# Starting a second stage's first gate, norms and weight turns inside the last feed-forward batches

### Which function is being tuned?

```python
x = L0_attn_x
xn = _layernorm(x, axis=-1)
s = _L0_attn_ref(xn, ...)              # state-space scan over 512 tokens, 16 states
g = _silu(_L0_ffn_ref(xn, ...))        # two layers: local attention, then a feed-forward
x = x + s * g                          # the first gate
xn = _layernorm(x, axis=-1)
s = _L1_attn_ref(xn, ...)              # starts with n = _ln(x, ln_g, ln_b), then MLPs on n
g = _silu(_L1_ffn_ref(xn, ...))        # starts with layernorm(x, ln1_w, ln1_b) @ in_proj_w.T
x = x + s * g
```

```python
h = (h - mu) / jnp.sqrt(var + 1e-05) * lg + lb
h = h @ w1 + b1
a, g = jnp.split(h, 2, axis=-1)
h = a * jax.nn.gelu(g, approximate=False)
x = x + h @ w2 + b2
```

### What was edited?

Part of the work that stood between the two stages is put into the feed-forward's last two batches, and the meeting of the engines at its end is gone. On ScalarE the silu of the first quarter stands ahead of batch 6, the copies of the turned weights behind batch 7, and the other three silus behind the two copies of the first turned z. On VectorE and TensorE the last batch has the additional parts marked `second`. The helpers are moved ahead of the loop, the statistics and norm helpers get new names, and the turned weights lie in banks 7 and 1 rather than 0, 1 and 2.

```diff
@@ ScalarE
+            def gate_silu(i):
+                act.wait_ge(f_added.sem, f_added.at((LAYERS - 1) * NB + 2 * i + 1, 1))
+                act.activation(quarter(state, i), quarter(state, i), ACT.Silu).then_inc(gate_silu_done, 1)
+
+            def copy_projections():
+                act.wait_ge(projections_turned, 1)
+                act.activation(inpT, bank[7][:, 0:3 * P], ACT.Copy)
+                act.activation(outpT, bank[1][:, 0:P], ACT.Copy)
+                act.activation(routT, bank[1][:, P:P + EXP], ACT.Copy).then_inc(projections_copied, 1)
...
+                else:
+                    with act.Fori(0, NB - 2) as b:
+                        ffn(b, act.snap(l * NB + b), True)
+                    gate_silu(0)
+                    ffn(NB - 2, it_last - 1, True)
+                    ffn(NB - 1, it_last, False)
+                    copy_projections()
                 if l + 1 < LAYERS:
                     leave(act, "act")
-                else:
-                    meet(act, "act", 4)
...
-            gate_silu(0)
-            act.wait_ge(projections_turned, 1)
-            act.activation(inpT, bank[0][:, 0:3 * P], ACT.Copy)
-            act.activation(outpT, bank[1][:, 0:P], ACT.Copy)
-            act.activation(routT, bank[2][:, 0:EXP], ACT.Copy).then_inc(projections_copied, 1)
-            for i in range(1, QUARTERS):
-                gate_silu(i)
-            act.activation(negmax[:, 0:1], pow_half[:, 0:1], ACT.Gelu)
...
             copy_z(0, 0)
+            for i in range(1, QUARTERS):
+                gate_silu(i)
+            act.activation(negmax[:, 0:1], pow_half[:, 0:1], ACT.Gelu)
             l1_turn(0, False, True)
@@ VectorE, in ffn
+                    if second:
+                        dve.wait_ge(x_reloaded, 16 * NB)
+                        for c in (x1_done, two_bank_emptied, s_out_done, x_mid_done, z_product_done, e_y_added):
+                            dve.sem_inc(c.sem, c.per)
+                        block_out(0, 0)
+                        x1_statistics(0, 0)
...
+                        if j == 0 and second:
+                            x1_normed(0, 0)
+                        if j == 1 and second:
+                            z_statistics(0, 0)
...
+                    if second:
+                        block_out(0, 1)
+                        x1_statistics(0, 1)
+                        z_normed(0, 0)
                     dve.wait_ge(f_down_filled.sem, f_down_filled.at(it, 1))
...
-                ffn(NB - 1, it_last, False, False, l + 1 < LAYERS)
+                ffn(NB - 1, it_last, False, False, l + 1 < LAYERS, l + 1 == LAYERS)
...
-            block_out(0, 0)
-            x1_statistics(0, 0)
-            x1_normed(0, 0)
-            z_statistics(0, 0)
-            block_out(0, 1)
-            x1_statistics(0, 1)
-            z_normed(0, 0)
             x1_normed(0, 1)
@@ TensorE
+            def turn_projections():
+                pe.wait_ge(second_weights_loaded, 16 * len(second_list))
+                for t in range(3):
+                    pe.transpose(bank[7][:, t * P:(t + 1) * P], inp_raw[:, t], ident[:])
+                pe.transpose(bank[1][:, 0:P], outp_raw, ident[:])
+                pe.transpose(bank[1][:, P:P + EXP], rout_raw[0:EXP], ident[0:EXP, 0:EXP]).then_inc(projections_turned, 1)
...
+                    if second:
+                        for c in (sg_turned, z_turned, fm_filled, t_filled, e_att_turned, e_y_filled):
+                            pe.sem_inc(c.sem, c.per)
+                        turn_sg(0, 0)
                     for j in range(FT):
...
+                        if j == FT - 1 and second:
+                            turn_projections()
+                            turn_sg(0, 1)
                         ins = pe.matmul(bank[6][:, :], w2[:, j], f_act[:, j], start=(j == 0), stop=(j == FT - 1))
...
-            pe.wait_ge(projections_copied, 1)
-            turn_sg(0, 0)
-            turn_sg(0, 1)
...
             turn_z(0, 0)
+            pe.wait_ge(projections_copied, 1)
             project_z(0, 0, 0)
```

More of the change, by code:

```diff
@@ L641, in _ @@
                 sp.dma_start(dst, src).then_inc(second_weights_loaded, 16)
-            meet(sp, "sp", 4)
             out_v = out.rearrange("b (m p) d -> p m b d", p=P)
@@ L822, in _ @@
                     leave(pool, "pool")
-                else:
-                    meet(pool, "pool", 4)
             def rstd(b, k, ag, vr, rs):
@@ L1151, in _ @@
                 copy_normed(it_first, 0)
-                with act.Fori(0, NB - 1) as b:
-                    ffn(b, act.snap(l * NB + b), True)
                 it_last = l * NB + NB - 1
-                ffn(NB - 1, it_last, False, l + 1 < LAYERS)
+                if l + 1 < LAYERS:
+                    with act.Fori(0, NB - 1) as b:
+                        ffn(b, act.snap(l * NB + b), True)
+                    ffn(NB - 1, it_last, False, True)
+                else:
+                    with act.Fori(0, NB - 2) as b:
+                        ffn(b, act.snap(l * NB + b), True)
+                    gate_silu(0)
+                    ffn(NB - 2, it_last - 1, True)
+                    ffn(NB - 1, it_last, False)
+                    copy_projections()
                 if l + 1 < LAYERS:
                     leave(act, "act")
-                else:
-                    meet(act, "act", 4)
-            def gate_silu(i):
-                act.activation(quarter(state, i), quarter(state, i), ACT.Silu).then_inc(gate_silu_done, 1)
-            gate_silu(0)
-            act.wait_ge(projections_turned, 1)
-            act.activation(inpT, bank[0][:, 0:3 * P], ACT.Copy)
-            act.activation(outpT, bank[1][:, 0:P], ACT.Copy)
-            act.activation(routT, bank[2][:, 0:EXP], ACT.Copy).then_inc(projections_copied, 1)
-            for i in range(1, QUARTERS):
-                gate_silu(i)
-            act.activation(negmax[:, 0:1], pow_half[:, 0:1], ACT.Gelu)
             for c in (mlp_gelu_done, w_copied, t_gelu_done, z2T_copied):
@@ L1435, in _, with tile_of, l1_statistics, l1_normed @@
                 dve.tensor_tensor(quarter(delta, i), quarter(delta, i), quarter(relu_delta, i), ALU.add).then_inc(delta_done, 1)
+            def tile_of(a, b):
+                return lambda m: a[:, bass.ds(b * SEQ + m * P, P)]
+            def l1_statistics(b, k, i, bn, ag, src):
+                for m in range(MT):
+                    ins = dve.bn_stats(l_stats[:, i, m], src(m))
+                ins.then_inc(bn.sem, 1)
+                wait_alone(dve, bn.sem, bn.at(b, k + 1))
+                for m in range(MT):
+                    ins = dve.bn_aggr(l_mv[:, i, m], l_stats[:, i, m])
+                ins.then_inc(ag.sem, 1)
+            def l1_normed(b, k, i, ag, rs, src, dst, done):
+                dve.wait_ge(ag.sem, ag.at(b, k + 1))
+                dve.wait_ge(rs.sem, rs.at(b, k + 1))
+                for m in range(MT):
+                    ins = dve.tensor_scalar(dst(m), src(m), l_mv[:, i, m, 0:1], l_rstd[:, i, m:m + 1], ALU.subtract, ALU.mult)
+                ins.then_inc(done.sem, 1)
+            def block_out(b, n):
+                dve.wait_ge(sg_turned.sem, sg_turned.at(b, n + 1))
+                dve.tensor_tensor(batch(x1, b + n), bank[0][:, :], batch(xn1, b + n), ALU.add).then_inc(x1_done.sem, 1)
+            def x1_statistics(b, n):
+                wait_alone(dve, x1_done.sem, x1_done.at(b, n + 1))
+                l1_statistics(b, n, 2, x1_stats_done, x1_aggr_done, tile_of(x1, b + n))
+            def x1_normed(b, n):
+                l1_normed(b, n, 2, x1_aggr_done, x1_rstd_done, tile_of(x1, b + n), tile_of(xn1, b + n), xn1_done)
+            def z_statistics(b, n):
+                dve.wait_ge(xn1_done.sem, xn1_done.at(b, n + 1))
+                l1_statistics(b, n, 1, z_stats_done, z_aggr_done, tile_of(xn1, b + n))
+            def z_normed(b, n):
+                if n:
+                    dve.wait_ge(n_scaled_done.sem, n_scaled_done.at(b, 1))
+                l1_normed(b, n, 1, z_aggr_done, z_rstd_done, tile_of(xn1, b + n), lambda m: z_tok[:, m], z_done)
             wait_alone(dve, delta_done, QUARTERS)
@@ L1544, in _, with ffn @@
                 leave(dve, "dve")
-                def ffn(b, it, nxt, later, lead=False):
+                def ffn(b, it, nxt, later, lead=False, second=False):
+                    if second:
[4 more added lines that the diff above has]
+                        x1_statistics(0, 0)
                     if lead:
@@ L1638, in norm_t @@
                 wait_alone(dve, t_gelu_done.sem, t_gelu_done.at(b, 0))
-                statistics(b, -2, 0, mid_stats_done, mid_aggr_done, lambda m: t_gelu[:, m])
+                l1_statistics(b, -2, 0, mid_stats_done, mid_aggr_done, lambda m: t_gelu[:, m])
             def make_x_mid(b):
-                normed(b, -2, 0, mid_aggr_done, mid_rstd_done, lambda m: t_gelu[:, m], lambda m: t_norm[:, m], t_normed)
```

(20 more changed lines are left out.)

### What did one profiled run look like?

The page is one execution under the profiler, slowest core; times in us unless marked ns, Lnnn a source line. Parts: engine busy times, 40 slices in busy tenths (PEclk is TensorE's granted clock), DMA queues, the critical chain, the costliest instruction groups (busy, mean ns, idle before and its releaser), DMA issues.

```text
span 1504.6 us, 31714 instructions
## 1 busy us (share of the span) xinstructions
PE 1422.8 (95%) x10016; PEld 883.7 (59%) x10016; DVE 1197.1 (80%) x2707; ACT 904.3 (60%) x2141; POOL 979.9 (65%) x1033
## 2 busy tenths in 40 slices
PE   4799999999989999999999989879999999999998
PEld 2366666666654466666666654335555657677776
DVE  5699999999976699999999976557665768878764
ACT  3677877778752487778777853424443443555544
POOL 5699999999941499999999951134332363654440
PEclk9899999999999999999999999989999999999999
DMA  5001111011020001010110115000000000000000
GB/s 153 14 19 33 25 27 24 20 29 31 22 72 7 18 20 33 22 31 17 24 31 21 33 33 144 0 1 1 0 0 0 0 1 1 8 8 7 7 15 15
DMA packets 35740, 36.52 MB, mean 24 GB/s; under 512 B 6271, under 2 KB 25814, under 8 KB 35670
## 3 DMA queue, kind: packets, MB, share of 16 engines
q1 hardware_dynamic: 35588, 35.62, 9.5%
q10 hardware_dynamic: 82, 0.02, 0.0%
HBM read 14.66 MB, written 2.10 MB: 11 GB/s over the span
## 4 chain that ended last, share of the span: by engine, by line
PE 79%; DVE 11%; issue 4%; POOL 3%; ACT 2%; ACTq 0%; DMA 0%; DVEq 0%; POOLq 0%; PEldq 0%
PE bank L1934 8%; PE bank L1997 7%; PE bank L2094 7%; PE bank L2336 6%; PE bank L2327 6%; PE bank L1972 4%; PE bank L1948 4%; PE bank L1956 4%; PE bank L1990 4%; PE bank L1939 4%; PE bank L2088 3%; PE bank L2152 3%; PE bank L2163 3%; PE bank L2153 3%; PE bank L2198 3%
## 5 line engine op out<-in xcount | busy, mean ns | idle before, releaser
L1091 ACT ACTIVATE scratch<-bank,big,scratch 128x128 f32<-128x128 f32 x512 | 229.6, 461 | 35.7 <-DVE big L1478 35.7
L700 POOL TENSOR_TENSOR scratch<-scratch,pow_half 128x8 f32<-128x8 f32 x128 | 212.1, 1657 | 11.6 <-POOL scratch L696 2.0
L1016 ACT ACTIVATE scratch<-bank 128x512 f32<-128x512 f32 x192 | 114.9, 598 | 118.1 <-PE bank L1939 95.9
L783 POOL TENSOR_TENSOR big<-big 128x512 f32 (+1 forms) x128 | 163.8, 1279 | 2.9 <-DVE big L1496 2.5
L1489 DVE TENSOR_TENSOR_SCAN big<-big,bank 128x512 f32<-128x512 f32 x128 | 155.5, 1215 | 2.3
L1934 PE MATMUL bank<-scratch 128*128 128x512 f32 x256 | 138.4, 624 | 6.3 <-ACT scratch L1011 6.1
L2336 PEld LDWEIGHTS bank<-scratch 128*128 128x128 f32 x1024 | 122.3, 192 | 25.1 <-issue 23.0
L1275 ACT ACTIVATE scratch<-bank 128x512 f32<-128x512 f32 x128 | 70.6, 596 | 110.5 <-PE bank L2336 86.2
L1997 PE MATMUL bank<-big,scratch 128*128 (+1 forms) x256 | 132.0, 597 | 0.0
L2094 PE MATMUL bank<-big,scratch 128*128 (+1 forms) x256 | 131.3, 594 | 0.0
L2336 PE MATMUL bank<-scratch 128*128 128x128 f32 x1024 | 122.9, 275 | 1.5 <-ACT scratch L1275 1.5
(11 more groups left out here) (237 smaller groups left out, 3396.0 us busy)
## 6 DMA issues: line engine op xcount, KB each, us to landing
scratch<-scratch SPq DMA_DIRECT2D x112, 128.0 KB, 2.3
big<-in_L_attn_x SPq DMA_DIRECT2D x16, 256.0 KB, 4.5
scratch<-in_L_attn_W SPq DMA_DIRECT2D x4, 512.0 KB
scratch<-big SPq DMA_DIRECT2D x16, 128.0 KB, 2.2
out<-big SPq DMA_DIRECT2D x8, 256.0 KB, 2.3
scratch<-big SPq DMA_DIRECT2D x16, 127.8 KB, 2.2
scratch<-in_L_ffn_wqkv SPq DMA_DIRECT2D x2, 768.0 KB
scratch<-in_L_attn_h_w SPq DMA_DIRECT2D x4, 256.0 KB
```

What stands on the lines that cost most here:

```text
L700: pool.tensor_tensor(rnorm[:, m % 2, h8], sumsq_c[:, h8], pow_half[:, 0:HEADS], ALU.pow).then_inc(rnorm_done.sem, 1)
L783: pool.tensor_tensor(batch(y_all, b), batch(y_all, b), ch[:, s % 2], ALU.add).then_inc(y_added.sem, 1)
L1016: ins = act.activation(out_ap, in_ap, ACT.Copy)
L1091: ins = act.activation(probs[:, eo, r], bank[4 + eo][:, r * KEYS:(r + 1) * KEYS], ACT.Exp, scale=rnorm[:, m % 2, HEADS + h:HEADS + h + 1], ...
```

### How long did it take before?

| what | before |
|---|---|
| time, median of 3 (lowest to highest) | 1508.3 us (1506.6 to 1509.07) |
| the profiled execution: its own time | 1506.28 us |
| the profiled execution: span, mean granted TensorE clock | 1504.6 us, 0.988 |
| busy: PE, PEld | 1422.8 us (95%), 883.7 us (59%) |
| busy: DVE, ACT, POOL | 1197.1 us (80%), 904.3 us (60%), 979.9 us (65%) |
| chain that ended last, by engine | PE 79%, DVE 11%, issue 4%, POOL 3%, ACT 2% |

### What did the forecast say?

The prediction took a serial chain of short steps at the seam, not throughput, as the bound. First gelu 7.5 us earlier, less 1.5 us for a slow clock, gave net 6 us: 1502.3 us, range 1498.8 to 1505.6.

### What happened to the run time?

The kernel now needs 0.56% less time.

The changed kernel took 1500.25 us (median of 4 runs, 1497.24 to 1500.89), the kernel before 1508.6 us on the same chip (4 runs, 1506.6 to 1509.07). The ratio is 0.9944 with a 95% interval of 0.9929 to 0.9959, so the change brought 8.4 us, between 6 and 11.

What follows compares the result with a forecast made beforehand.

Steps and rivals of the forecast that it cites:

- The silu ahead of batch 6 costs 1.1 us: Before batch 6 on ScalarE: table load, silu, table load back, 3.6 us against 2.51 idle; everything behind about 1.1 us later.
- The last batch hides about half of VectorE's added work of 5.5 us: Last feed-forward batch: add, statistics, norm and more statistics between VectorE's three products, some 5.5 us, about half hidden.
- the last product at 970.8: End of VectorE's products in the last batch: about 970.8 instead of 968.7, before adding batch 6's 1.1 us.
- Weight turns and the second gate turn until 972.5: Behind the last product, TensorE's weight turns and second gate turn were to last until about 972.5.
- add, statistics, norm, turn and two copies, until 978.6: Behind the second gate turn: add 0.7, statistics 1.5, norm 1.1, turn 1.1, two affine copies 1.6 us; until about 978.6.
- ScalarE's table load, three silus and table load back end the wait: Behind the two copies on ScalarE: 5.7 us with the small activation, putting the first gelu at about 984.4.
- first gelu at 985.5: Second stage's first gelu: about 984.4, with batch 6's 1.1 us about 985.5, so 7.5 us earlier.
- 1.5 us off for a slow clock after the first gelu: Second stage: TensorE, having idled, probably still at the lower clock when the gelus release it; 1.5 us off, net 6 us.
- The other side: VectorE's GpSimd waits stretch the last batch 5 us more, gate and norms delayed; ends near 1509.5. Within 0.2%: 0.14; slower: 0.04.
- the 23.1 us that the forecast began from: Seam from the last residual add (969.9) to the first gelu (992.98): TensorE runs short pieces at half clock.

### Why the prediction held, and where it was off

The prediction was 1502.3 us, a gain of 6 us, within 1498.8 to 1505.6; measured were 1500.25 us and a gain of 8.4 us (6 to 11). The main cause is the one it argued from. Between the feed-forward and the second stage stood a chain of short dependent steps, and VectorE's share of it now runs under the last feed-forward batch. With VectorE's parts put back behind the batch (and the second gate turn with them, which then ran beside the statistics and off the path), the kernel took 1506.59 us (ratio 0.9991, 0.9978 to 1.0004). The stretch from batch 5's residual add to the second stage's first gelu was 39.14 us, against 32.41 with them inside and 39.96 before the change: 6.73 of the 7.55 us. In that kernel the silu of the first quarter, its first gate product and turn and the weight turns still stood in the last batches, three silus still stood behind the copies, and the meeting was still gone: without VectorE's parts all this brought 0.82 us. VectorE's parts need the early gate in turn, so the 6.73 us are what they add to it. Below, "the stretch" is this one, and "the norm of z" is the norm that the second stage starts from.

- **The silu ahead of batch 6 costs 1.1 us.** Right: two changes of table and a silu, 3.6 us where ScalarE had been idle for 2.5; batch 6 ended 1.08 us later.
- **The last batch hides about half of VectorE's added work of 5.5 us; the last product at 970.8, with the delay of batch 6 at 971.9.** About half was right, but the batch came out 0.65 us longer than that. What the sum moves is the moment at which VectorE's last elementwise product releases TensorE, 15.72 us after batch 5's residual add before the change (968.74 - 953.02). It came at 19.54 us (972.88 - 953.34), against 18.9 forecast. VectorE's work ahead of it was 4.3 us busy, and the batch up to VectorE's last product grew by 2.76. The step took the first gate product as ready when the batch begins. It wasn't: GpSimd stood idle for 5.45 us and formed it at 963.25, since TensorE gave the semaphore's starting value only inside the batch, and TensorE waited 1.35 us for the product. With this value given early, the norm of z came 0.71 us sooner after batch 6's residual add, about the size of this miss.
- **Weight turns and the second gate turn until 972.5, as a lump on the way to the norm.** They are on the path and took 1.40 us (972.88 to 974.28) rather than 1.7. The forecast had them behind the last product; in the kernel they stand ahead of the last down product, which is off the path. Moved behind that product, the weight turns freed 0.74 us up to the norm of z, and the stretch fell by 1.06. No part of the gain comes from turning the weights ahead of the last down product.
- **Then add, statistics, norm, turn and two copies, until 978.6.** The terms add up to 978.5, 6.0 us; they took 5.6 (974.31 to 979.92). So the 0.65 us that the batch ran over were made good by the steps behind it, which were 0.3 and 0.4 us shorter than forecast: that the total came out so close is in part luck.
- **ScalarE's table load, three silus and table load back end the wait; first gelu at 985.5.** It came at 985.75, which is 985.43 when the two traces are laid over each other at batch 5's residual add. The table work took 5.75 us (979.94 to 985.69), 5.7 forecast. But they were not the only end: with two of these silus taken out of the way, ScalarE was ready at 982.33 and the stretch stayed at 32.42 us, as TensorE's first projection at half clock (5.4 us) was just as late. The prediction had not counted that projection as a candidate.
- **1.5 us off for a slow clock after the first gelu.** This is the step that failed, and the term that made the forecast too small. While ScalarE was busy with its tables, TensorE was not idle but projecting, from 979.35 on, and the granted clock was 0.80 in the window 984 to 986 and 1.00 from 986. The first eight pieces of the up products took 3.88 us, against 3.78 in the kernel before: 0.1 us in place of 1.5. (Nor was the clock at half for all of the 23.1 us that the forecast began from: before the change it was 1.00 up to 972, and 0.50 in the windows from 974 to 990.) Without this term the sum gives 7.5 us, and the traces show 7.55.
- **The other side** (VectorE's waits for GpSimd stretch the last batch by 5 us more, and delays of GpSimd eat the rest) did not come. In the last batch VectorE waited 0.64 us for GpSimd ahead of the first norm, and the batch's residual add came 14.21 us after the one before it rather than 8.05. GpSimd's second-stage gate waited for the silus until 984.38, but its results were not needed before the path had moved on: the start of the down products of batch 0 (L2272 before, L2278 after), 2.6 us behind the first gelu, shows the same gain (42.52 us from batch 5's residual add before, 34.98 after, 7.54 less).

What is left between 7.55 us on the traces and 8.4 us on the medians is within the interval, and single executions differ by that much: the two profiled ones lie 5.6 us apart, of which 7.2 had been gained by the experts' first products (7.55 less the 0.32 us by which the changed trace was behind at batch 5's residual add) and 1.7 was given back in the part where the clock of the one lapsed once more. Why it lapses in one execution and not in another stays open.

### What carries over to other kernels?

At the seam of two stages, look for the serial chain and ask which of its steps already have their inputs while the last pass of the stage before runs. A step hidden there pays even if that pass gets longer: here the last residual add came 3.5 us later (14.21 us after the one before it instead of 10.71, with VectorE's parts in and out) and the second stage's first gelu still came 6.7 us sooner after batch 5. When work moves ahead, its starting values have to move further ahead still, and a long idle time that the profile gives to "issue" is the place to look. Put only what the chain needs ahead of it; the weight turns, needed by nobody yet, held the next norm back by 0.74 us where they stood, and a few instructions later they fell into TensorE's idle time.

### What did the runs show of the hardware?

- VectorE's four norms of x1's second batch took 3.92 us in the kernel before (986.08 to 990.0), where three GpSimd multiplications ran back to back beside them (985.94 to 989.66), and 1.60 us after, where one ran (978.13 to 979.39); four such tiles of the first batch take 1.12 us at 969.10, with GpSimd idle. In the kernel before, the last of the four began at 989.66, as the third multiplication ended. The Trainium skill, page "SBUF — State Buffer", section "Who interferes with whom", says that a tensor_scalar in a two-port mode and a GpSimd instruction shut each other out for a whole instruction; these durations agree with that. So moving the silus, which holds GpSimd's next gate back, also took a collision away from VectorE, and before the change these norms stood on the path to the first projection. It is not the source of the gain: with VectorE's parts put back behind the batch they took 1.60 us too, and all but 0.82 us of the gain was lost. What the collision costs by itself, no run here separates. The row before the change:

```profile
986.08 3.92 DVE L1606 TENSOR_SCALAR big<-big,scratch 128x128 f32<-128x128 f32 x4 [0.72 <-POOL scratch L832]
```

and after it:

```profile
978.64 1.60 DVE L1459 TENSOR_SCALAR big<-big,scratch 128x128 f32<-128x128 f32 x4 [0.43 <-POOL scratch L829]
```

- A silu between two gelus cost, besides its own 1.06 us, 1.31 us for each change of table, load included (952.95 to 954.26 and 955.32 to 956.63).
- TensorE's granted clock went from 0.99 (2.4 GHz) in the changed kernel's window 976 to 978 to 0.50 (1.2 GHz) in the next, after three 2 us windows in which it had been busy for 1.34, 1.13 and 0.39 us. It rose within the window 984 to 986, after three with 1.08, 2.00 and 2.00 us.
